# A vision-transformer tower on one NeuronCore: the pieces of an iteration issued in a new order

## The chip, the core and the metric

The kernel runs on one NeuronCore of a Trainium2 chip. The metric is the device time of one execution in microseconds (us). The kernel before took 5903.79 us, the median of 3 runs (5896.9 to 5905.69).

A core has five engines that run their own instruction streams in program order: PE (TensorE: matmuls and transposes), DVE (VectorE), ACT (ScalarE), POOL (GpSimd) and SP (SyncE, which here only issues DMAs). An engine waits for another only at an explicit semaphore wait, and everything behind the waiting instruction on that engine waits with it.

## The reference

64 images of 256 tokens pass through a token mixer, a 16-head attention with two kinds of weights, and a top-2 mixture of 8 experts. Cut to what matters here (the attention is where the change acts):

```
S       = Q K^T / sqrt(16)                     # 16 heads, 256 x 256 each, per image
W_tau   = softmax(S)                           # needs the row maximum first
W_sigma = 1 / ((1 + |S| / beta)^2 + t^2), rows normalised
f       = 0.5 * (W_tau V) + 0.5 * (W_sigma V)
x2      = layernorm(h + x1 + ln_w * norm(f Wo^T + bo) + ln_b)
route each token of x2 to 2 of 8 experts, expert MLP, combine
```

## The kernel before

The first part, the tower, goes over the 64 images (called batches) as a software pipeline: one iteration i of the loop works on six batches at once, i+3 (token mixer: `kv`, `q_tok`, `den`, `num`, `mix_out`, then the first layernorm), i+2 (x1, its Q and K projections, and their split in three bf16 parts), i+1 (V, row maxima), i (attention scores and weights), i-1 (end of the attention, `y_proj`, layernorms 2 and 3) and i-2 (routing). In each engine's `step` function the line `on(M, 0, ...)` issues a piece for batch i; A, B, X, M, C, D stand for i+3, i+2, i+1, i, i-1, i-2. The order in which the calls are written in `step` is the order of the instructions on that engine. Nothing else schedules. After the tower come the expert MLPs and the combine, which the change leaves alone.

The attention of one batch, in the order of its data:

- `part_low` (POOL, L1179) ends the split of Q and K into bf16 parts; `store_qk` (SP, L420) writes the parts to DRAM; `load_stacks` (SP, L435) reads them back as `q_stack` and `k_stack`, 96 partition rows each, six DMAs (384, 256 and 128 KB, twice). There are two stacks of each kind, by the parity of the batch, so the load of batch n waits for `sh_full` of batch n-2, its last shifted scores.
- `max_scores` (PE, L575), head by head: the scores of one head go to the single bank `b_ps`, `head_max` (DVE, L956) reduces them to `rmax`, and the next head waits for that (`mx_ready`). After the 16th, `max_parts` (DVE, L965 to L974), `max_transposed` (PE, L582) and `maxrow_copy` (ACT, L807) make the row of negative maxima, and `load_maxrow` (SP, L441) brings it by three 8 KB DMAs into three more partitions of `q_stack`.
- `raw(p)` (PE, L595, `raw_ps`) are the scores of head pair p; `magnitudes` (DVE, L981), `polynomial` (POOL, L1185 and L1189) and `cauchy_weights` (ACT) turn them into W_sigma. `shifted(p)` (PE, L595, `sh_ps`) are the scores minus their maxima: the same matmul with 99 rows of `q_stack`, so `shifted(0)` waits for `load_maxrow` (`maxrow_in`). `softmax_weights` (ACT, L814) exponentiates them.
- `weighted(t, kind)` (PE, L609) multiplies four heads' weights with V, `weighted_copy`, `weighted_transposed` and `norm_quad` normalise them.

The SP engine's order in an iteration is: `load_stacks(i+1)`, `load_x(i+4)`, `store_qk(i+2)`, `store_h2(i-1)`, `load_maxrow(i+1)`, `store_x2(i-1)`. Each but the last two waits for its own input, and all are issued in this order on one DMA queue.

Of the kernel before, what the change touches and what calls it, by code (L numbers as in the profile page):

```python
# [30 lines left out]
SROWS = 16 * len(PARTS_Q)  # L31
NPART = 3
# [148 lines left out]
def tower(nc, g):  # L181
# [9 lines left out]
    with ctx:  # L191
# [215 lines left out]
        with nc.Block() as block:  # L407
            @block.sync
            def _(sp):
# [42 lines left out]
                def step(i, nb):  # L452
                    if has(i + 1, nb):
                        load_stacks(i + 1)
                    if has(i + 4, nb) and i.c + 4 >= 2:
                        load_x(i + 4)
                    if has(i + 2, nb):
                        store_qk(i + 2)
                    if has(i + -1, nb):
                        store_h2(i + -1)  # L460
                    if has(i + 1, nb):
                        load_maxrow(i + 1)
                    if has(i + -1, nb):
                        store_x2(i + -1)
# [9 lines left out]
            def _(pe):  # L474
# [188 lines left out]

                def step(i, nb):
                    A, B, X, M, C, D = (has(i + d, nb) for d in (3, 2, 1, 0, -1, -2))

                    def maxima(*heads):
                        for h in heads:
                            if X:
                                max_scores(i + 1, h)  # L670

                    def raw(pair):
                        if M:
                            scores(i, pair, raw_ps, SROWS, "z_ready", "raw_full")

                    def raw_ahead():

                        if X:
                            scores(i + 1, 0, raw_ps, SROWS, "z_ready", "raw_full")

                    def shifted(pair):
                        if M:
                            scores(i, pair, sh_ps, SROWS + NPART, "p_ready", "sh_full")
# [4 lines left out]

                    on(C, -1, weighted_transposed, 2)
                    on(X, 1, project_v)  # L690
                    on(D, -2, x2_transposed)
                    raw(1)
                    shifted(0)
                    on(A, 3, kv, 0)
                    on(C, -1, weighted, 3, 0)
                    on(C, -1, weighted, 3, 1)
                    on(D, -2, logits)
                    on(C, -1, weighted_transposed, 3)
                    on(B, 2, x1_transposed)
                    raw(2)  # L700
                    shifted(1)
                    on(A, 3, kv, 1)
                    shifted(2)
                    on(D, -2, positions)
                    on(B, 2, project, 0)
                    raw(3)
                    on(A, 3, q_tok)
                    on(B, 2, project, 1)
                    maxima(0)
                    shifted(3)  # L710
                    maxima(1)
                    on(A, 3, den, 0)
                    on(A, 3, den, 1)
                    maxima(2)
                    raw(4)
                    maxima(3)
                    on(M, 0, weighted, 0, 0)
                    on(M, 0, weighted, 0, 1)
                    maxima(4)
                    on(C, -1, f_transposed)  # L720
                    shifted(4)
                    maxima(5)
                    on(M, 0, weighted_transposed, 0)
                    on(C, -1, y_proj, 0)
                    maxima(6)
                    raw(5)
                    maxima(7)
                    on(C, -1, y_proj, 1)
                    maxima(8)
                    on(A, 3, num, 0)  # L730
                    shifted(5)
                    maxima(9)
                    on(A, 3, num, 1)
                    maxima(10)
                    raw(6)
                    on(M, 0, weighted, 1, 0)
                    maxima(11)
                    on(M, 0, weighted, 1, 1)
                    maxima(12)
                    shifted(6)  # L740
                    raw(7)
                    maxima(13)
                    on(M, 0, weighted_transposed, 1)
                    on(A, 3, mix_out, 0)
                    maxima(14)
                    on(A, 3, mix_out, 1)
                    maxima(15)
                    on(X, 1, max_transposed)
                    shifted(7)
                    on(M, 0, weighted, 2, 0)  # L750
                    raw_ahead()
                    on(M, 0, weighted, 2, 1)

# [3 lines left out]
            def _(act):  # L757
# [84 lines left out]
                def step(i, nb):  # L842
                    A, B, X, M, C, D = (has(i + d, nb) for d in (3, 2, 1, 0, -1, -2))
# [4 lines left out]

                    on(C, -1, cauchy_weights, 7)
                    on(A, 3, ek_tile, 0)  # L850
                    on(M, 0, softmax_weights, 0)
# [3 lines left out]
                    on(C, -1, weighted_copy, 3)  # L855
                    if B:
                        copy_out(i + 2, a_ps, x1_t[i.par], "x1t_full", "x1t_ready", (("v_full", -1),))
                    on(M, 0, softmax_weights, 1)
                    on(M, 0, cauchy_weights, 0)
                    on(M, 0, softmax_weights, 2)  # L860
                    on(A, 3, ek_tile, 1)
                    on(M, 0, cauchy_weights, 1)
                    on(B, 2, qk_bias, 0)
                    on(A, 3, exp_minus_q)
                    on(M, 0, softmax_weights, 3)
                    on(B, 2, qk_bias, 1)
                    on(M, 0, cauchy_weights, 2)
                    on(M, 0, weighted_copy, 0)
                    on(M, 0, softmax_weights, 4)
                    if C:  # L870
                        copy_out(i + -1, t_ps, f_t, "ft_full", "ft_ready", (("y_full", 0),))
                    on(M, 0, cauchy_weights, 3)
                    on(A, 3, reciprocal)
                    on(M, 0, softmax_weights, 5)
                    on(M, 0, cauchy_weights, 4)
                    on(C, -1, rsqrt, 2, "yn_ready", 2)
                    on(M, 0, weighted_copy, 1)
                    on(M, 0, softmax_weights, 6)
                    on(M, 0, cauchy_weights, 5)
                    on(X, 1, maxrow_copy)  # L880
                    on(M, 0, softmax_weights, 7)
                    on(A, 3, rsqrt, 0, "hn_ready", 2)
                    on(M, 0, weighted_copy, 2)
                    on(C, -1, rsqrt, 3, "x2_ready", 2)
                    on(M, 0, cauchy_weights, 6)
# [5 lines left out]
            def _(dve):  # L891
# [177 lines left out]
                def step(i, nb):  # L1069
                    A, B, X, M, C, D = (has(i + d, nb) for d in (3, 2, 1, 0, -1, -2))  # L1070
                    last = (i.par + 1) % 2

                    def maxima(*heads):
                        for h in heads:
                            if X:
                                head_max(i + 1, h)
# [4 lines left out]

                    on(M, 0, magnitudes, 0)
                    on(C, -1, norm_quad, 2)
                    on(M, 0, magnitudes, 1)
                    on(A, 3, ekv_tile, 0)
                    on(B, 2, stats, 1, lambda lt: h1[:, lt, :], "h1_ready", 1, 1)
# [4 lines left out]
                    on(C, -1, norm_quad, 3)  # L1091
                    on(D, -2, choose)
                    on(M, 0, magnitudes, 2)
# [3 lines left out]
                    maxima(0, 1)  # L1097
                    on(D, -2, place)
                    on(B, 2, part_high)
                    maxima(2, 3)  # L1100

                    on(M, 0, magnitudes, 4)
                    on(A, 3, denominators)
                    maxima(4, 5)
                    on(M, 0, norm_quad, 0)
                    maxima(6)

                    on(M, 0, magnitudes, 5)
                    maxima(7)
                    on(C, -1, y_bias)  # L1110
                    maxima(8)
                    if C:
                        stats(i + -1, 2, lambda lt: yb[:, lt, :], "yb_ready", 1, 1)
                    maxima(9)
                    on(B, 2, part_mid)
                    maxima(10)

                    on(M, 0, magnitudes, 6)
                    maxima(11)
                    on(A, 3, mixed_values)  # L1120
                    maxima(12)
                    if C:
                        normalise(i + -1, 2, lambda lt: yb[:, lt, :], yn, "yn_ready", ("yw_ready",))
                    maxima(13)
                    on(M, 0, norm_quad, 1)
                    maxima(14, 15)
                    on(X, 1, max_parts)

                    on(M, 0, magnitudes, 7)
                    on(A, 3, stats, 0, a_half, "mix_full", 1, 1)  # L1130
                    if C:
                        stats(i + -1, 3, lambda lt: h2[last][:, lt, :], "h2_ready", 1, 1)
                    on(A, 3, normalise, 0, a_half, hn, "hn_ready", ("hg_ready",))
                    if C:
                        if has(i + -3, nb):
                            dve.wait_ge(x2_out[last], (i + -3).landed())
                        normalise(i + -1, 3, lambda lt: h2[last][:, lt, :], x2[last], "x2_ready", ("x2t_full",))
# [4 lines left out]
            def _(pool):  # L1142
# [66 lines left out]
                def step4(i, nb, ring):  # L1209

                    A, B, M, C, D = (has(i + d, nb) for d in (3, 2, 0, -1, -2))
                    for pair in range(nh // 2):
                        if M:
                            polynomial(i, pair)
# [532 lines left out]
```

## Time and profile before

| | |
|---|---|
| median of 3 runs | 5903.79 us |
| profiled execution | 5910.38 us, of which its span is 5908.3 us |
| PE busy | 4646.6 us (79% of the span) |
| DVE busy | 3699.0 us (63%) |
| ACT busy | 2979.7 us (50%) |
| POOL busy | 2808.1 us (48%) |
| DMA moved | 360.04 MB, mean 61 GB/s |

A busy time is the sum over one engine's instructions; what the kernel loses is in the idle stretches between them, and a row of the timeline says in brackets how long the engine had been idle before it and what ended that. "b_ps <- k_stack,q_stack" reads: writes `b_ps`, reads the other two. Names are without buffer numbers. PEclk is the share of its full clock that PE was granted.

### The profile page before, as it was taken

The page shows a single profiled execution, that of the slowest core. Times are in us where ns is not written, and L with a number is a line of the kernel's source. Part 1 is how long each engine was busy: PE and PEld are TensorE (multiplying, and loading weights), DVE is VectorE, ACT ScalarE, POOL GpSimd, SP SyncE. Part 2 cuts the span into 40 slices and gives each one's busy share as a digit, 9 for nine tenths or more (in the row PEclk, how much of TensorE's full clock was granted, in tenths as well). Part 3 has the DMA queues.
Part 4 walks back from the last instruction along what each step waited for, and adds up shares of the span by engine and source line. Part 5 has one row for each costly group of instructions (what it writes and reads, how often), then busy time and mean ns, then how long its engine had stood idle before and what let it go on. Part 6 is the DMA issues. An engine that isn't in the chain of part 4 may idle for free. (4 is left out here: it accounts for less than half of the span.)

```text
span 5908.3 us, 105034 instructions
## 1 busy us (share of the span) xinstructions
PE 4646.6 (79%) x32960; PEld 3471.8 (59%) x32960; DVE 3699.0 (63%) x7861; ACT 2979.7 (50%) x4753; POOL 2808.1 (48%) x2506
## 2 busy tenths in 40 slices
PE   5888788888888888888888878865999999999300
PEld 4555555555555555555555555535999999999300
DVE  3677667677676767676676767754555555555322
ACT  1766666666666676666666666661222222222000
POOL 2555555555555555555555555542222222222466
PEclk7988888888888989898888889877999999999655
DMA  2221222212122222212122221212111111111466
GB/s 59 50 59 44 57 52 51 57 45 61 46 54 55 51 58 51 58 47 59 46 55 53 51 58 47 58 28 77 59 52 54 62 58 63 44 49 46 120 177 169
DMA packets 199035, 360.04 MB, mean 61 GB/s; under 512 B 36324, under 2 KB 156518, under 8 KB 185446
## 3 DMA queue, kind: packets, MB, share of 16 engines
q1 hardware_dynamic: 165990, 290.14, 18.2%
q0 software_dynamic: 32768, 67.29, 4.6%
q14 instruction: 236, 1.93, 0.1%
q8 instruction: 41, 0.67, 0.1%
HBM read 220.87 MB, written 135.00 MB: 60 GB/s over the span
## 5 line engine op out<-in xcount | busy, mean ns | idle before, releaser
L956 DVE TENSOR_REDUCE rmax<-b_ps 128x2 f32<-128x512 f32 x1024 | 701.5, 685 | 460.6 <-PE b_ps L575 455.7
L1185 POOL TENSOR_TENSOR zb<-z_sb,b 128x512 f32<-128x512 f32 x512 | 533.5, 1042 | 792.2 <-DVE z_sb L981 790.4
L1572 ACT ACTIVATE h_f<-h_ps 128x512 f32<-128x512 f32 x512 | 305.3, 599 | 962.6 <-PE h_ps L1540 946.7
L981 DVE TENSOR_SCALAR z_sb<-raw_ps 128x1024 int32<-128x1024 int32 x512 | 623.2, 1217 | 264.9 <-PE raw_ps L595 194.7
L814 ACT ACTIVATE p_sb<-sh_ps 128x1024 f32<-128x1024 f32 x512 | 522.6, 1021 | 407.1 <-PE sh_ps L595 404.0
L1189 POOL TENSOR_TENSOR u_sb<-zb,z_sb 128x512 f32<-128x512 f32 x512 | 650.8, 1271 | 128.8 <-POOL zb L1185 120.2
L575 PE MATMUL b_ps<-k_stack,q_stack 96*128 96x256 bf16 x2048 | 405.3, 280 | 242.9 <-DVE rmax L956 199.6
L1552 PE MATMUL o_ps<-w_hi,ht_hi 128*128 128x256 f32 x2048 | 571.1, 279 | 0.0
L1552 PE MATMUL o_ps<-w_hi,ht_lo 128*128 128x256 f32 x2048 | 565.7, 276 | 0.0
L1552 PE MATMUL o_ps<-w_lo,ht_hi 128*128 128x256 f32 x2048 | 565.5, 276 | 0.0
L834 ACT ACTIVATE g_sb<-u_sb 128x1024 f32<-128x1024 f32 x512 | 541.2, 1057 | 16.2
L1499 POOL TENSOR_TENSOR w_lo<-w_raw,w_hi (+1 forms) x64 | 95.2, 1492 | 867.0 <-ACT w_hi L1565 867.0
L575 PEld LDWEIGHTS b_ps<-k_stack,q_stack 96*128 96x128 bf16 x2048 | 146.7, 98 | 526.9 <-DVE rmax L956 399.0
L595 PE MATMUL raw_ps<-q_stack,k_stack 96*128 96x256 bf16 x2048 | 361.4, 306 | 63.0 <-DVE z_sb L981 61.3
L1540 PE MATMUL h_ps<-xt_hi,w_lo 128*128 128x512 f32 x1024 | 404.3, 395 | 0.0
L1540 PE MATMUL h_ps<-xt_lo,w_hi 128*128 128x512 f32 x1024 | 402.4, 393 | 0.0
L1540 PE MATMUL h_ps<-xt_hi,w_hi 128*128 128x512 f32 x1024 | 398.8, 389 | 2.1 <-DVE xt_lo L1595 2.1
L1552 PEld LDWEIGHTS o_ps<-w_hi,ht_lo 128*128 128x128 f32 x2048 | 384.7, 188 | 0.0
L1552 PEld LDWEIGHTS o_ps<-w_hi,ht_hi 128*128 128x128 f32 x2048 | 384.6, 188 | 0.0
L1552 PEld LDWEIGHTS o_ps<-w_lo,ht_hi 128*128 128x128 f32 x2048 | 384.5, 188 | 0.0
L822 ACT ACTIVATE u_sb<-z_sb,b 128x512 f32<-128x512 f32 x512 | 366.1, 715 | 0.0
L1605 DVE TENSOR_TENSOR ht_lo<-h_f,ht_hi 128x512 fp32r<-128x512 f32 x512 | 354.4, 692 | 17.7
(186 smaller groups left out, 10925.4 us busy)
## 6 DMA issues: line engine op xcount, KB each, us to landing
qk_dram<-qkp SPq DMA_DIRECT2D x384, 128.0 KB
eo_dram<-eo SPq DMA_DIRECT2D x64, 512.0 KB, 2.6
q_stack<-qk_dram SPq DMA_DIRECT2D x64, 384.0 KB
k_stack<-qk_dram SPq DMA_DIRECT2D x64, 384.0 KB
xb<-in_x SPq DMA_DIRECT2D x64, 256.0 KB, 18.7
q_stack<-qk_dram SPq DMA_DIRECT2D x64, 256.0 KB
k_stack<-qk_dram SPq DMA_DIRECT2D x64, 256.0 KB
h_dram<-h SPq DMA_DIRECT2D x64, 256.0 KB, 2.2
```

What stands on the lines that cost most here:

```text
L575: mm = pe.matmul(b_ps[:, lt * 256:lt * 256 + 256], q_stack[b][0:SROWS, slot(h), lt * P:lt * P + P], k_stack[b][0:SROWS, slot(h), :], start ...
L595: mm = pe.matmul(ps[:, j, mt, :], k_stack[b][0:nrows, slot(2 * pair + j), mt * P:mt * P + P], q_stack[b][0:nrows, slot(2 * pair + j), :], ...
L814: act.activation(dst.rearrange("p j m n -> p (j m n)"), sh_ps[:, :, :, :].rearrange("p j m n -> p (j m n)"), ACT.Exp, scale=SC).then_inc(s ...
L822: act.activation(u_sb[b][:, 0, :], z_sb[b][:, 0, :], ACT.Square, bias=b4[:, h:h + 1])\
L834: act.activation(dst.rearrange("p j m n -> p (j m n)"), u_sb[b][:, :, :].rearrange("p j n -> p (j n)"), ACT.Exp, scale=-1.0).then_inc(s["g ...
L956: dve.tensor_reduce(rmax[:, slot(h), :], b_ps[:, :].rearrange("p (l m) -> p l m", l=2), AX, ALU.max)\
L981: dve.tensor_scalar(z_sb[b][:, :, :].rearrange("p j n -> p (j n)").bitcast(I32), raw_ps[:, :, :, :].rearrange("p j m n -> p (j m n)").bitc ...
L1185: pool.tensor_tensor(zb[:, :], z_sb[b][:, 1, :], b8[:, h:h + 1].broadcast_to((P, 512)), ALU.add)\
L1189: pool.tensor_tensor(u_sb[b][:, 1, :], zb[:, :], z_sb[b][:, 1, :], ALU.mult).then_inc(s["u_pool"], 1)
L1540: mm = pe.matmul(h_ps[f % 4][:, :], w[:, piece, col:col + P], v[q.b][:, dk, :], start=(dk == 0 and n == 0), stop=(dk == 1 and n == 2))
L1552: mm = pe.matmul(o_ps[:, j, :], v[q.b][:, f, j * P:j * P + P], w[:, piece, col:col + 256], start=(f == 0 and n == 0), stop=(f == fts - 1 a ...
L1605: dve.tensor_tensor(ht_lo[q.b][:, f, :], h_f[f % 2][:, :], ht_hi[q.b][:, f, :], ALU.subtract)\
```

## The change

No instruction is added or taken away, apart from a few register instructions of the loop. All five engines get a new order of the same pieces, and several functions move by one iteration against the others (among them `y_bias` and layernorms 2 and 3 on DVE and ACT from C to D, `mix_out` and layernorm 0 from A to B, `residual` and `remainder` on POOL from B to A, and the maxima of heads 12 to 15 on PE from X to M). Cut to its core:

```diff
@@ SP @@
                 def step(i, nb):
-                    if has(i + 1, nb):
-                        load_stacks(i + 1)
                     if has(i + 4, nb) and i.c + 4 >= 2:
                         load_x(i + 4)
                     if has(i + 2, nb):
                         store_qk(i + 2)
+                    if has(i + 2, nb):
+                        load_stacks(i + 2)
                     if has(i + -1, nb):
                         store_h2(i + -1)
@@ PE @@
+                    on(M, 0, max_scores, 12)
...
+                    on(X, 1, max_scores, 0)
...
+                    on(X, 1, max_scores, 11)
@@ DVE @@
-                    on(C, -1, y_bias)
+                    on(D, -2, y_bias)
@@ POOL @@
+                    on(M, 0, polynomial, 4)
+                    on(B, 2, part_low)
...
+                    on(X, 1, polynomial, 3)
+                    on(A, 3, remainder)
```

The SP engine, before: one iteration of its DMAs, from the stacks of one batch to those of the next. `q_stack0` and `q_stack1` are the stacks of even and odd batches, `mrow` is the row of maxima, and what an instruction waits for stands in brackets.

```order
L435 DMA q_stack1<-qk_dram1 48x1x4096 [waits sh_full,qk_out1]
L435 DMA q_stack1<-qk_dram1 32x1x4096
...
L413 DMA xb0<-in_x 64x1024 [waits mix_full]
L420 DMA qk_dram0<-qkp 8x16x512 [waits stack_in0,part_l]
L420 DMA qk_dram0<-qkp 8x16x512 x5
L446 DMA h2_dram<-h2_1 128x2x256 [waits h2_ready]
L441 DMA q_stack1<-mrow 1x16x256 [waits mt_ready]
L441 DMA q_stack1<-mrow 1x16x256 x2
L450 DMA x2_dram<-x2_1 128x2x256 [waits x2_ready]
L435 DMA q_stack0<-qk_dram0 48x1x4096 [waits sh_full,qk_out0]
```

The row of maxima of the odd batch goes out first, then `store_x2`, then the stacks of the next, even batch.

The SP engine now, over the same stretch:

```order
L420 DMA qk_dram0<-qkp 8x16x512 [waits stack_in0,part_l]
L420 DMA qk_dram0<-qkp 8x16x512 x5
L435 DMA q_stack0<-qk_dram0 48x1x4096 [waits sh_full,qk_out0]
L435 DMA q_stack0<-qk_dram0 32x1x4096
...
L446 DMA h2_dram<-h2_1 128x2x256 [waits h2_ready]
L441 DMA q_stack1<-mrow 1x16x256 [waits mt_ready]
L441 DMA q_stack1<-mrow 1x16x256 x2
L450 DMA x2_dram<-x2_1 128x2x256 [waits x2_ready]
L413 DMA xb1<-in_x 64x1024 [waits mix_full]
```

The stacks of the even batch now go out in front of `store_h2` and of the odd batch's row of maxima, right behind the `store_qk` whose data they read. (Of the six L435 rows two stand here.)

PE before, from `shifted(7)` of one batch (the first row) to `shifted(0)` of the next (the last but one):

```order
L595 MATMUL sh_ps<-q_stack,k_stack 128x256 x4
L609 MATMUL pv_ps<-p_sb,v_sb 32x256 x8
L595 MATMUL raw_ps<-q_stack,k_stack 128x256 x4
L609 MATMUL pv_ps<-g_sb,v_sb 32x256 x8
L619 MATMUL pv_ps<-ident,f_sb 128x128 x4
L563 MATMUL b_ps<-wva,x_t 128x256 x4
L532 MATMUL t_ps<-ident,x_1 128x128 x4
L595 MATMUL raw_ps<-q_stack,k_stack 128x256 x4
L595 MATMUL sh_ps<-q_stack,k_stack 128x256 x4
L484 MATMUL a_ps<-wkv_sb,xb 128x128 x4
```

PE now, from `shifted(7)` of one batch to `shifted(0)` of the next and one piece beyond:

```order
L595 MATMUL sh_ps<-q_stack,k_stack 128x256 x4
L595 MATMUL raw_ps<-q_stack,k_stack 128x256 x4
L609 MATMUL pv_ps<-p_sb,v_sb 32x256 x8
L609 MATMUL pv_ps<-g_sb,v_sb 32x256 x8
L582 MATMUL b_ps<-identb,mparts 48x128 x2
L619 MATMUL pv_ps<-ident,f_sb 128x128 x4
L563 MATMUL b_ps<-wva,x_t 128x256 x4
L595 MATMUL raw_ps<-q_stack,k_stack 128x256 x4
L484 MATMUL a_ps<-wkv_sb,xb 128x128 x4
L532 MATMUL t_ps<-ident,x_1 128x128 x4
L609 MATMUL pv_ps<-p_sb,v_sb 32x256 x8
L595 MATMUL sh_ps<-q_stack,k_stack 128x256 x4
```

Three pieces have moved in between the two: the transpose of the maxima (L582, before it stood in front of `shifted(7)`), one `kv` (L484) and one `weighted` (L609). The 16 maxima, which stood in one half of the iteration, now stand from the third piece behind `shifted(1)` to the next iteration's `shifted(7)`.

## Rows read from the trace of the kernel before

**Rows 1.** Sums by stretch (first row: columns), the steady tower and its dense half.
```profile
core 0: us, PE busy (x) PEld busy (x) DVE busy (x) ACT busy (x) POOL busy (x), PEclk, DMA share, GB/s
2033.00:2061.60 28.60, 22.66 (x189) 15.54 (x187) 24.47 (x50) 19.59 (x29) 17.68 (x14) 1.00 0.12 37
150.00:3900.00 3750.00, 3033.82 (x22406) 2041.11 (x22404) 2641.10 (x5842) 2537.58 (x4021) 2111.35 (x1724) 0.89 0.22 53
```
**Rows 2.** Instructions on the tile mparts: once per batch, first and last start.
```profile
L974 DVE TENSOR_TENSOR mparts<-nmr,mparts x64: 301/301/304, 131.0 to 3923.8; 128x32 bf16<-128x32 f32 x64
```
**Rows 3.** Timeline of PE: start us, us, instruction, idle before and its releaser.
```profile
2003.12 0.61 PE L595 MATMUL sh_ps<-q_stack,k_stack 99*128 99x256 bf16 x4
...
2010.65 0.60 PE L532 MATMUL t_ps<-ident,x 128*128 128x128 f32 x4
2011.53 0.61 PE L595 MATMUL raw_ps<-q_stack,k_stack 96*128 96x256 bf16 x4 [0.28 <-DVE z_sb L981]
2011.98 0.60 PE L595 MATMUL sh_ps<-q_stack,k_stack 99*128 99x256 bf16 x4
...
2032.73 0.39 PE L575 MATMUL b_ps<-k_stack,q_stack 96*128 96x256 bf16 x2 [0.96 <-DMA k_stack<-qk_dram]
...
2061.60 0.27 PE L582 MATMUL b_ps<-identb,mparts 128*48 128x128 bf16 x2 [2.20 <-DVE mparts L974]
```
**Rows 4.** Timeline of DVE: layernorm 3 that store_x2 waits for, part_mid.
```profile
2008.90 1.44 DVE L929 TENSOR_SCALAR x<-h,mv,rs 128x256 f32<-128x256 f32 x2 [2.12 <-issue]
...
2049.32 1.70 DVE L943 CAST qkp<-qkr 128x1024 bf16<-128x1024 f32 x1
```
**Rows 5.** Waits of SP and of PE by releaser: us in total, times, longest.
```profile
SPq L73 <- DVE x L929: 258.6, 56, 5.1
PEld b_ps L575 <- DMA k_stack<-qk_dram: 45.1, 27, 7.8
```
**Rows 6.** DMA issues: line, count, KB each, median us from issue to landing.
```profile
q_stack<-qk_dram SPq DMA_DIRECT2D x64, 384.0 KB
xb<-in_x SPq DMA_DIRECT2D x64, 256.0 KB, 18.7
h_dram<-h SPq DMA_DIRECT2D x64, 256.0 KB, 2.2
q_stack<-mrow SPq DMA_DIRECT2D x192, 8.0 KB, 1.9
```
**Rows 7.** Sums by stretch, while a batch's stacks are loaded.
```profile
2008.00:2013.00 5.00, 4.29 (x30) 3.72 (x31) 4.03 (x7) 4.94 (x10) 2.63 (x3) 1.00 0.16 57
2013.00:2018.00 5.00, 4.09 (x49) 2.57 (x48) 3.45 (x9) 4.32 (x8) 1.32 (x2) 1.00 0.80 146
...
2028.00:2033.00 5.00, 4.04 (x24) 2.54 (x23) 1.23 (x1) 1.43 (x3) 2.30 (x2) 0.97 0.09 34
```
**Rows 8.** The first batch: part_low on POOL, then PE's first maximum.
```profile
69.15 2.12 POOL L1179 TENSOR_TENSOR qkp<-qkr,qkp 128x1024 bf16<-128x1024 f32 x1 [0.81 <-DVE qkp L943]
...
100.04 0.61 PE L575 MATMUL b_ps<-k_stack,q_stack 96*128 96x256 bf16 x2 [7.42 <-DMA k_stack<-qk_dram]
```
**Rows 9.** Sums by stretch: PE between shifted(7) and shifted(0); PE after the first wait.
```profile
2003.66:2011.98 8.32, 7.33 (x58) 4.18 (x58) 6.04 (x16) 5.68 (x12) 5.08 (x5) 0.79 0.07 25
...
100.00:107.00 7.00, 5.38 (x16) 3.26 (x16) 2.68 (x4) 0.00 (x0) 2.12 (x1) 0.50 0.01 3
```
**Rows 10.** Timeline of PE: a kv and a weighted at full clock.
```profile
2012.42 1.06 PE L484 MATMUL a_ps<-wkv_sb,xb 65*128 65x128 f32 x8
2013.40 1.07 PE L609 MATMUL pv_ps<-p_sb,v_sb 128*32 128x256 f32 x16
```

More of the change, by code:

```diff
@@ L662, in positions, with raw_scores, shifted_scores @@
                     pe.matmul(t_ps[:, 2 * c:3 * c], ones_b[:, :], h1_, start=False, stop=True).then_inc(s["lc_full"], 1)
+                def raw_scores(n, pair):
+                    scores(n, pair, raw_ps, SROWS, "z_ready", "raw_full")
+                def shifted_scores(n, pair):
+                    scores(n, pair, sh_ps, SROWS + NPART, "p_ready", "sh_full")
                 def step(i, nb):
                     A, B, X, M, C, D = (has(i + d, nb) for d in (3, 2, 1, 0, -1, -2))
[L667 to L683, printed above, removed]
                     def on(there, d, what, *args):
@@ L687, in on @@
                             what(i + d, *args)
+                    on(C, -1, shifted_scores, 5)
+                    on(C, -1, weighted, 1, 1)
+                    on(C, -1, raw_scores, 6)
+                    on(M, 0, max_scores, 12)
+                    on(B, 2, mix_out, 0)
+                    on(M, 0, max_scores, 13)
+                    on(C, -1, weighted_transposed, 1)
+                    on(C, -1, raw_scores, 7)
+                    on(M, 0, max_scores, 14)
+                    on(C, -1, shifted_scores, 6)
@@ L689, in step @@
+                    on(M, 0, max_scores, 15)
+                    on(B, 2, mix_out, 1)
+                    on(C, -1, shifted_scores, 7)
+                    on(M, 0, raw_scores, 0)
+                    on(C, -1, weighted, 2, 0)
+                    on(C, -1, weighted, 2, 1)
+                    on(M, 0, max_transposed)
                     on(C, -1, weighted_transposed, 2)
                     on(X, 1, project_v)
+                    on(M, 0, raw_scores, 1)
+                    on(A, 3, kv, 0)
@@ L711, in step @@
[L711 to L719, printed above, removed]
+                    on(X, 1, max_scores, 2)
+                    on(M, 0, shifted_scores, 3)
+                    on(M, 0, raw_scores, 3)
+                    on(X, 1, max_scores, 3)
@@ new lines, in step @@
+                    on(A, 3, den, 0)
+                    on(M, 0, weighted, 0, 0)
+                    on(A, 3, den, 1)
+                    on(X, 1, max_scores, 4)
+                    on(M, 0, weighted, 0, 1)
+                    on(X, 1, max_scores, 5)
+                    on(B, 2, project, 1)
+                    on(X, 1, max_scores, 6)
+                    on(M, 0, raw_scores, 4)
+                    on(A, 3, num, 0)
+                    on(M, 0, shifted_scores, 4)
+                    on(X, 1, max_scores, 7)
@@ L720, in step @@
+                    on(M, 0, raw_scores, 5)
+                    on(X, 1, max_scores, 8)
+                    on(M, 0, weighted_transposed, 0)
                     on(C, -1, f_transposed)
-                    shifted(4)
-                    maxima(5)
-                    on(M, 0, weighted_transposed, 0)
+                    on(X, 1, max_scores, 9)
+                    on(A, 3, num, 1)
+                    on(M, 0, weighted, 1, 0)
+                    on(X, 1, max_scores, 10)
                     on(C, -1, y_proj, 0)
-                    maxima(6)
@@ L741, in step @@
[L741 to L752, printed above, removed]
+                    on(X, 1, max_scores, 11)
@@ L842, in step @@
                 def step(i, nb):
-                    A, B, X, M, C, D = (has(i + d, nb) for d in (3, 2, 1, 0, -1, -2))
+                    A, B, M, C, D = (has(i + d, nb) for d in (3, 2, 0, -1, -2))
                     def on(there, d, what, *args):
@@ L1090, in step @@
                     on(X, 1, v_bias)
-                    on(C, -1, norm_quad, 3)
                     on(D, -2, choose)
-                    on(M, 0, magnitudes, 2)
+                    on(X, 1, head_max, 0)
                     on(D, -2, count)
                     on(A, 3, ekv_tile, 1)
-                    on(M, 0, magnitudes, 3)
-                    maxima(0, 1)
-                    on(D, -2, place)
+                    on(M, 0, magnitudes, 2)
+                    on(X, 1, head_max, 1)
+                    on(C, -1, norm_quad, 3)
@@ L1099, in step @@
+                    on(X, 1, head_max, 2)
+                    on(D, -2, place)
+                    on(X, 1, head_max, 3)
+                    on(X, 1, head_max, 4)
+                    on(M, 0, magnitudes, 3)
+                    on(X, 1, head_max, 5)
+                    on(A, 3, denominators)
+                    on(X, 1, head_max, 6)
+                    on(M, 0, magnitudes, 4)
+                    on(X, 1, head_max, 7)
                     on(B, 2, part_high)
-                    maxima(2, 3)
@@ L1102, in step @@
[L1102 to L1104 removed]
+                    on(X, 1, head_max, 8)
                     on(M, 0, norm_quad, 0)
[L1106 to L1114 removed]
@@ L1115, in step @@
[L1115 to L1137, printed above, removed]
+                    on(X, 1, head_max, 9)
@@ L1209, in step4, with on @@
                 def step4(i, nb, ring):
[L1211 to L1214, printed above, removed]
-                        if pair == 0 and B:
-                            residual(i + 2, (ring + 2) % 4)
-                        if pair == 3 and B:
-                            remainder(i + 2)
-                        if pair == 4 and D:
-                            scatter(i + -2)
-                        if pair == 5 and B:
-                            part_low(i + 2)
-                        if pair == 6 and C:
-                            attention_norm(i + -1, (ring + 3) % 4)
-                        if pair == 7 and A:
-                            mixer_norm(i + 3)
+                    A, B, X, M, C, D = (has(i + d, nb) for d in (3, 2, 1, 0, -1, -2))
+                    def on(there, d, what, *args):
+                        if there:
+                            what(i + d, *args)
+                    on(M, 0, polynomial, 4)
+                    on(B, 2, part_low)
+                    on(M, 0, polynomial, 5)
+                    on(M, 0, polynomial, 6)
+                    on(C, -1, attention_norm, (ring + 3) % 4)
+                    on(M, 0, polynomial, 7)
+                    on(A, 3, mixer_norm)
+                    on(X, 1, polynomial, 0)
+                    on(A, 3, residual, (ring + 3) % 4)
+                    on(X, 1, polynomial, 1)
+                    on(D, -2, scatter)
+                    on(X, 1, polynomial, 2)
+                    on(X, 1, polynomial, 3)
+                    on(A, 3, remainder)
                 pool_turns(pool, nb, step4)
```

101 lines of the change are left out of this document (53 added, 48 removed).

## The prediction

> **What bounds the kernel now.** I read the sums by stretch first, then the recurrence of one instruction, then one iteration on PE's timeline, and last the DMA views. The sums show where an iteration's time is: between 150 and 3900 us PE is busy 3033.82 of 3750 us, DVE 2641.1, ACT 2537.6, POOL 2111.4 [rows 1]. No engine is full. The 64 starts of L974, from 131.0 to 3923.8 us, lie 3792.8 / 63 = 60.2 us apart: that is one iteration [rows 2]. So of each 60.2 us PE is busy 0.809 * 60.2 = 48.7 and DVE 42.4.
>
> On PE's timeline the iteration has two halves. From 2003.1 to 2032.7 there are no maxima, and in that half the granted clock falls for a while (0.79 between the two shifted scores [rows 9]). From 2032.73 to 2061.60 all 16 maxima pass through the one bank, at full clock, with PE busy 22.66 of 28.60 us, a share of 0.79 [rows 1, 3].
>
> The first maximum at 2032.73 ended a wait of 0.96 us for `k_stack`; over the tower such a wait came 27 times in 64 [rows 3, 5]. So a chain through the DMA queue is about as long as the iteration itself: layernorm 3 ends on DVE at 2008.90 + 1.44 = 2010.34, SP issues `store_x2`, which it had waited for 56 times [rows 4, 5], then the six stack loads, and 22.4 us after DVE's end (2032.73 - 2010.34) PE can take the first maximum. The DMA share in between goes from 0.80 down to 0.09: the load's tail runs on few DMA engines, but until it ends the stacks are not there [rows 7]. The first batch shows the same chain alone: 28.8 us from the end of `part_low` (69.15 + 2.12) to the first maximum (100.04), with PE idle 7.42 us before it [rows 8]; that includes the store.
>
> **The change, part by part.** No piece is added or removed, so the work of each engine stays: 48.7 us on PE, 42.4 on DVE. What changes is who waits for whom.
>
> *SP.* `load_stacks` now stands in front of `load_maxrow`, not behind it. In steady state SP issues the stacks of batch j+1, then `store_h2`, then the maxima of batch j. The stacks' load still waits for the last shifted scores of batch j-1, because the buffer has the same parity. The row of maxima is needed by `shifted(0)` of batch j, and PE stops there until it has landed.
>
> How long it takes to land behind the stacks is in the issue view: `load_x`, 256 KB, today stands directly behind the stack loads and lands 18.7 us after its issue. `store_h2` has the same size, stands elsewhere, and lands after 2.2 us; the maxima's row, three DMAs of 8 KB, after 1.9 us [rows 6]. So a transfer put behind the stacks waits for the stacks, about 17 us, whatever its own size. I take it that the row of maxima will wait so too, since it goes over the same queue.
>
> The Trainium skill, "DMA: Bandwidth & Descriptors", section "Queues, rings and completion order", says that each DMA engine takes the descriptors of its ring in order, but that completion is not FIFO per issuing engine: a small DMA that uses few rings can be done before a large one in front of it. By the first half the row waits as `load_x` does, which the 18.7 us bear out; by the second it could slip past, and that would be the first rival below. The section "Why a DMA increments its semaphore by 16 and not by 1" would let a copy of 16 rows, as these are, run on all 16 engines, and so meet the slowest; no row here shows it for these three DMAs.
>
> That closes a new loop, once per iteration: `shifted(7)` of batch j-1 -> stacks of j+1 -> maxima's row of j -> `shifted(0)` of j -> ... -> `shifted(7)` of j. Its DMA part I take from the old chain, 22.4 us from the releasing instruction's end to PE's next matmul; the old one had `store_x2` in front of the stacks and the new one has `store_h2` between stacks and row, equal in size, so I exchange the one for the other. (By the first batch's 28.8 us, counted from `part_low`, the stacks land at about the same time: `part_mid` takes 1.70 us, `part_low` 2.12, and both stand early in the iteration beside the last maxima [rows 4, 8].)
>
> *PE.* The rest of the loop is PE's way from `shifted(0)` to `shifted(7)`. Between `shifted(7)` and the next `shifted(0)` the old order has 7.33 us of PE work [rows 9]; the new one puts the maxima's transpose (0.27 [rows 3]), a `kv` (1.06) and a `weighted` (1.07) there too [rows 10], together 9.7 us. Those run beside the load, so PE then stands for about 22.4 - 9.7 = 12.7 us in every iteration. All the rest, 48.7 - 9.7 = 39.0 us of busy time at the mean clock of 0.89, must come after it, the 16 maxima and their DVE reductions included. Bounds for that stretch:
> - if PE never waits and has the old mean clock: 39.0 us, an iteration of 22.4 + 39.0 = 61.4;
> - at full clock the same work is 39.0 * 0.89 = 34.7 us; with the busy share of the old dense half, 0.79, it takes 43.8, an iteration of 66.2;
> - never waiting and at full clock: 34.7, an iteration of 57.1;
> - waiting as in the dense half, at the old mean clock: 39.0 / 0.79 = 49.2, an iteration of 71.6.
>
> I take 64.0, between the first two. That PE has no waits at all is unlikely, since each maximum still needs its reduction out of the one bank, and the routing and layernorms hang between; that it has as many as in the dense half is less likely than there, since the maxima now stand further apart with other work between them, which is the gain of the new order.
>
> *DVE, ACT, POOL.* Spreading the maxima takes nothing off DVE's 42.4 us. About a third of them (magnitudes 7, 0 and 1, layernorms, the parts of the maxima, a `norm_quad`) comes before `shifted(0)` in the new order and is hidden by PE's 12.7 us; the other 28 fit beside PE's 39. Moving `y_bias` with layernorms 2 and 3, `residual` and `remainder` by one iteration changes no amount, and their consumers still stand behind them. I cost these edits at nothing: the cover is PE's stretch, and if it were gone DVE's 28 us plus the 22.4 would still be only 50. POOL's and ACT's own totals, 33.9 and 40.7 us of an iteration by [rows 1], lie below as well.
>
> **The sum.** 64.0 - 60.2 = 3.8 us more per iteration. The loop closes 62 times: at the first batch the row waits for the second batch's stacks and at the last there are no stacks in front, and I let these two cancel. 62 * 3.8 = 236 us. The profiled execution took 5910.4 us, so 6146; it lies 6.6 us above the median of 3, so 6140 for the median. Everything after the tower is untouched.
>
> **Rivals.**
> - *The row is not held up by the stacks.* For it: 8 KB against 1.5 MB, and it needs the queue's order to hold on each DMA engine. Against it: `load_x`. Then PE passes `shifted(0)` and stops at the first maximum of j+1, some 6.2 us of PE work later (three scores, two transposes, a `kv`, a `weighted` and the logits, at 0.6 and 1.06 us [rows 3, 10]). Of 39.0 us 32.8 are left behind the load: 55.2 packed, 22.4 + 32.8 * 0.89 / 0.79 = 59.4 dense, middle 57.3, 2.9 less per iteration: 5910 - 180 = 5730, 5724 for the median. This is the faster side; it decides from the moment the row lands within 9.7 us of `shifted(7)`.
> - *The loop closes as I say, but PE packs better behind it.* After 12.7 us of rest all else has caught up, so PE may run nearly without waits at full clock. Between 57.1 and 61.4 us: 5712 to 5980; equal to before at 60.2, that is with 37.8 us from `shifted(0)` to `shifted(7)`. For it: maxima spread over the iteration. Against: DVE's chain of routing and reductions also starts only at `shifted(0)`, and PE's first microseconds will be slow, as after the first batch's wait of 7.42 us, when the clock stood at 0.50 for the next 7 us with PE busy 5.38 of them [rows 8, 9].
> - *The clock makes it worse.* PE stands 12.7 us each time; if the clock stays at its lower level (1.2 GHz) for long behind each rest, the iteration goes to 68.2 to 71.6 us: 6400 to 6610. For it the same row; against it, the old first half, where it fell only to 0.79 over one stretch.
>
> **How the numbers follow.** The forecast, iterations of 61.4 to 68.2 us, gets 0.72, and its own range is 5980 to 6400. The row slipping past gets 0.08, better packing 0.10 (0.06 of it faster, 0.02 each equal and slower), the clock 0.10. The range 5980 to 6400 leaves out the first rival, half of the second and most of the third, about 0.2. A measurement of this kernel can tell about 0.2% (12 us, or 0.2 us per iteration) from no change. Faster 0.14, same 0.03, slower 0.83.
>
> **What would show it.** In the profile after: PE idle some 12 us before the first `sh_ps` matmul of each batch, with "DMA q_stack <- mrow" as its releaser, which has no such row today; the issue-to-landing time of `mrow` up from 1.9 us to 15 or more, that of `load_x` no shorter by itself; no wait of the first maximum for `k_stack`; and L974 64 us apart. I am wrong if `mrow` still lands in 2 to 5 us, or if PE's stretch from `shifted(0)` to `shifted(7)` is under 38 us.

## The result and the profile after

The changed kernel takes 6389.01 us, the median of 4 runs (6383.7 to 6397.94), where the kernel before took 5904.74 (5896.9 to 5913.44) beside it. The ratio is 1.0821, with a 95% interval of 1.0802 to 1.0841: it is 8.2% slower. The direction was forecast, and the time lies inside the range, but the loss is 484 us against a forecast of 236.

The profiled execution has a span of 6381.7 us, 473.4 more than before. As in [rows 2], the start of one instruction per batch gives the iteration (L962 here is L974 of the kernel before):

```profile
L962 DVE TENSOR_TENSOR mparts<-nmr,mparts x64: 301/302/307, 136.8 to 4409.2; 128x32 bf16<-128x32 f32 x64
```

(4409.2 - 136.8) / 63 = 67.8 us, 7.6 more than the 60.2 before; 62 * 7.6 = 471 us. So the whole loss is in the tower's iterations. The sums by stretch (columns as in [rows 1]) show one iteration from `shifted(7)` on, then the load in finer steps, then the steady tower:

```profile
2041.00:2051.00 10.00, 7.21 (x74) 5.22 (x78) 8.52 (x26) 7.59 (x15) 7.16 (x6) 1.00 0.69 134
2051.00:2067.00 16.00, 0.80 (x17) 0.24 (x10) 2.33 (x5) 0.85 (x3) 10.03 (x10) 0.64 0.26 66
2067.00:2079.00 12.00, 12.00 (x67) 8.92 (x68) 3.91 (x18) 6.05 (x9) 0.00 (x0) 0.50 0.00 0
2079.00:2108.00 29.00, 26.69 (x208) 17.98 (x206) 25.11 (x47) 25.04 (x39) 16.34 (x13) 0.99 0.08 24
...
2047.00:2052.00 5.00, 4.75 (x42) 3.60 (x40) 4.86 (x12) 4.59 (x10) 4.35 (x4) 1.00 0.97 198
2052.00:2057.00 5.00, 0.00 (x0) 0.00 (x0) 1.33 (x3) 0.00 (x0) 3.79 (x4) 0.85 0.37 82
2057.00:2063.00 6.00, 0.00 (x0) 0.00 (x0) 0.00 (x0) 0.00 (x0) 4.66 (x6) 0.50 0.15 56
2063.00:2067.00 4.00, 0.05 (x1) 0.05 (x2) 0.00 (x0) 0.00 (x0) 0.85 (x1) 0.50 0.08 10
...
170.00:4400.00 4230.00, 2987.32 (x22511) 2073.64 (x22509) 2556.99 (x5860) 2542.82 (x4035) 2119.88 (x1728) 0.82 0.19 47
```

In the second row three engines nearly stand still: PE is busy 0.80 of 16 us, ACT 0.85, DVE 2.33; POOL still works, 10.03 us. Meanwhile the DMA share falls from 0.97 to 0.15 and 0.08, which is 16 * 0.15 = 2.4 and 16 * 0.08 = 1.3 of the 16 DMA engines, the same tail as in [rows 7]. PE's timeline of this stretch, and SP's, tell who waits for what (start us, us, instruction, idle before and its releaser). PE's first:

```profile
2040.37 0.60 PE L595 MATMUL sh_ps<-q_stack,k_stack 99*128 99x256 bf16 x4
...
2046.17 0.27 PE L582 MATMUL b_ps<-identb,mparts 128*48 128x128 bf16 x2 [2.27 <-DVE mparts L962]
...
2066.95 1.04 PE L595 MATMUL sh_ps<-q_stack,k_stack 99*128 99x256 bf16 x4 [15.20 <-DMA q_stack<-mrow]
...
2076.66 0.63 PE L575 MATMUL b_ps<-k_stack,q_stack 96*128 96x256 bf16 x2
```

And SP's, the DMAs that it issues:

```profile
2041.29 1.94 SPq L435 DMA_DIRECT2D q_stack<-qk_dram  x3
2043.28 1.34 SPq L435 DMA_DIRECT2D k_stack<-qk_dram  x3
2045.11 0.42 SPq L446 DMA_DIRECT2D h_dram<-h  x1
2047.03 1.86 SPq L441 DMA_DIRECT2D q_stack<-mrow  x3
```

SP issues the stacks right after `shifted(7)` ends at 2040.97, then `store_h2`, then the row at 2047.03. PE gets the row at 2066.95, 19.9 us after its issue. The first maximum then passes at 2076.66 without a wait. Over the whole run, the waits (us in total, times, longest) say the same:

```profile
PE sh_ps L595 <- DMA q_stack<-mrow: 967.5, 63, 22.8
```

The DMA issues of this kernel (count, KB each, median us from issue to landing) answer to [rows 6]:

```profile
xb<-in_x SPq DMA_DIRECT2D x64, 256.0 KB, 19.1
...
h_dram<-h SPq DMA_DIRECT2D x64, 256.0 KB, 20.8
x_dram<-x SPq DMA_DIRECT2D x64, 256.0 KB, 19.3
...
q_stack<-mrow SPq DMA_DIRECT2D x192, 8.0 KB, 5.0
```

967.5 / 63 = 15.4 us of PE's wait per batch, in all but one of them. `store_h2`, which landed after 2.2 us [rows 6], now takes 20.8. The 5.0 of the row is a median over single DMAs. Its three DMAs count on one semaphore: in the iteration above 39 of their 48 increments come by 2052.5, and the last nine between 2058.9 and 2066.9. The view doesn't show the landing that matters; PE's wait does.

### The profile page after: what moved, and what is told of

It reads as the page before. It is cut to its first block and busy times, and to the rows that moved or that the text cites. A ratio compares the mean times of both kernels' runs of the same rounds, so it can differ in the third digit from the quotient of the medians.

```text
span 6381.7 us, 105132 instructions
## 1 busy us (share of the span) xinstructions
PE 4586.2 (72%) x32960; PEld 3497.6 (55%) x32960; DVE 3605.5 (56%) x7861; ACT 2974.4 (47%) x4753; POOL 2811.7 (44%) x2506
## 5 line engine op out<-in xcount | busy, mean ns | idle before, releaser
L595 PE MATMUL sh_ps<-q_stack,k_stack 99*128 99x256 bf16 x2048 | 391.7, 325 | 979.9 <-DMA q_stack<-mrow 967.5
L595 PEld LDWEIGHTS sh_ps<-q_stack,k_stack 99*128 99x128 bf16 x2048 | 217.3, 112 | 1082.8 <-issue 566.4
L828 ACT ACTIVATE f_sb<-pv_ps 128x512 f32<-128x512 f32 x256 | 151.8, 593 | 1181.4 <-PE pv_ps L609 1181.4
L937 DVE TENSOR_TENSOR v_sb<-b_ps,row_bv 128x512 f32<-128x512 f32 x64 | 44.3, 692 | 1042.9 <-PE pv_ps L609 1042.9
L575 PE MATMUL b_ps<-k_stack,q_stack 96*128 96x256 bf16 x2048 | 420.2, 288 | 164.2 <-DVE rmax L944 150.9
L813 ACT ACTIVATE u_sb<-u_sb,c 128x512 f32<-128x512 f32 x512 | 365.8, 714 | 80.7 <-POOL u_sb L1173 76.7
## 6 DMA issues: line engine op xcount, KB each, us to landing
xb<-in_x SPq DMA_DIRECT2D x64, 256.0 KB, 19.1
h_dram<-h SPq DMA_DIRECT2D x64, 256.0 KB, 20.8
```

The source lines that it names most:

```text
L575: mm = pe.matmul(b_ps[:, lt * 256:lt * 256 + 256], q_stack[b][0:SROWS, slot(h), lt * P:lt * P + P], k_stack[b][0:SROWS, slot(h), :], start ...
L595: mm = pe.matmul(ps[:, j, mt, :], k_stack[b][0:nrows, slot(2 * pair + j), mt * P:mt * P + P], q_stack[b][0:nrows, slot(2 * pair + j), :], ...
L813: act.activation(u_sb[b][:, 1, :], u_sb[b][:, 1, :], ACT.Ln, bias=c16[:, h + 1:h + 2])\
```

## The experiments

In this section the loop is cut in two, as means over batches 8 to 57 worked out from each trace: A from the end of `shifted(7)` to the start of the next `shifted(0)`, B from there to the end of its `shifted(7)`. Before: A 9.2, B 51.4. After: A 25.5, B 42.5. The first four have one run each; the kernel before took 5913.98 us on their chip.

**e1: the row in front of `store_h2`.**

```diff
+                    if has(i + 1, nb):
+                        load_maxrow(i + 1)
                     if has(i + -1, nb):
                         store_h2(i + -1)
-                    if has(i + 1, nb):
-                        load_maxrow(i + 1)
```

> The changed kernel with one swap on SP: load_maxrow in front of store_h2, both still behind the stack loads. Theory Q (the queue): what holds shifted(0) is the row of maxima in the DMA queue behind the stacks and behind store_h2; in the changed kernel's trace the row landed 3.8 us after the stacks, of which store_h2's share is about 3.3. So some 3 us per iteration should go: L974 65 us apart instead of 67.8, the wait of sh_ps for mrow 12 us each instead of 15.4, about 6200 us. Rival R (the order): the new order of the pieces on PE and DVE and PE's lower mean clock (0.82 against 0.89 in the tower) cost the time, and PE's wait for the row only shows time that would be lost elsewhere: within 20 us of 6389.

Measured: 6279.75 us, 109 less than after; A is 23.4, 2.1 shorter, and B 42.9. The wait stays, with less in it:

```profile
PE sh_ps L595 <- DMA q_stack<-mrow: 843.6, 63, 22.2
```

So `store_h2` between stacks and row costs about 2 us per iteration; the stacks in front of both are the next suspect.

**e2: the row in front of the stacks.** SP's step is `load_x`, `store_qk`, `store_h2`, `load_maxrow`, `load_stacks`, `store_x2`.

```diff
-                    if has(i + 2, nb):
-                        load_stacks(i + 2)
                     if has(i + -1, nb):
                         store_h2(i + -1)
                     if has(i + 1, nb):
                         load_maxrow(i + 1)
+                    if has(i + 2, nb):
+                        load_stacks(i + 2)
```

> The changed kernel with the SP order store_qk, store_h2, load_maxrow, load_stacks, store_x2: the row of maxima in front of the stacks, the stacks still in front of store_x2. Theory Q: the row lands in about 2 us and the wait of sh_ps for mrow is gone; the stacks now start only after maxrow_copy, some 6 us later than in the changed kernel, and PE waits for them at the first maximum instead. From maxrow_copy's end to the stacks' landing about 22 us, from the first maximum to the next maxrow_copy about 38: an iteration of 60, about 5900 us. Rival R: still above 6250, since the order of PE, DVE, ACT and POOL is unchanged.

Measured: 6286.06 us, far from the 5900 of the theory that the row's place makes the loss. The row now lands after 1.9 us, and A is 10.5. But the wait has moved to the first maximum, as the waits show:

```profile
PE b_ps L575 <- DMA k_stack<-qk_dram: 1050.7, 64, 22.3
```

One such wait on PE's timeline:

```profile
2079.32 0.60 PE L595 MATMUL sh_ps<-q_stack,k_stack 99*128 99x256 bf16 x4
2080.79 0.60 PE L595 MATMUL raw_ps<-q_stack,k_stack 96*128 96x256 bf16 x4
2095.69 0.61 PE L575 MATMUL b_ps<-k_stack,q_stack 96*128 96x256 bf16 x2 [14.29 <-DMA k_stack<-qk_dram]
```

1050.7 / 64 = 16.4 us per batch, about as much as the row's 15.4. B is 56.2, this wait included. The first maximum comes 32.3 us behind `shifted(7)` on average; without the wait it would have come some 16 behind it (32.3 - 16.4). In the kernel before it comes 30.5 behind, with little waiting [rows 5].

**e3: the new order with SP's old step**, and **e4: the old order with SP's new step.** They take the change apart: e3 is the changed kernel with `load_stacks(i + 1)` first in SP's step, e4 the kernel before with

```diff
-                    if has(i + 1, nb):
-                        load_stacks(i + 1)
...
+                    if has(i + 2, nb):
+                        load_stacks(i + 2)
```

> The changed kernel with the SP order of the kernel before, the other four engines in their new order. Theory Q: no wait for the row of maxima; the stacks wait for store_x2 and so for layernorm 3, about 2 us later than in the run with the row first: an iteration of 61 to 63, 5960 to 6080 us. Rival R: above 6250.

> The kernel before with only SP's order changed as in the change. Theory Q: the loop shifted(7) to stacks to row to shifted(0) now costs 25.5 us where the old one has 9.2, and the old order's stretch from shifted(0) to shifted(7) is 51.4 us, perhaps 3 to 6 less without its own wait for the stacks: an iteration of 71 to 77, 6550 to 6950 us, slower than the whole change. Rival R: SP's order alone changes little, below 6050.

Measured: e3 6335.18, e4 6804.46 us. SP's move alone costs 890 us on the old order (6804 - 5914), but only 54 on the new one (6389 - 6335). And the new order of the other engines, with SP untouched, costs 421 by itself; my 5960 to 6080 for e3 was wrong. In e3 the wait is that of e2:

```profile
PE b_ps L575 <- DMA k_stack<-qk_dram: 1087.6, 64, 24.6
```

In e4 it is that of after:

```profile
PE sh_ps L595 <- DMA q_stack<-mrow: 757.4, 63, 18.6
```

In all five kernels with a wait, the load of the stacks sits in the loop; only its consumer differs. The load itself, from the start of its first 8 KB packet to that of its last, takes 19.3 us before, 19.1 after and 19.0 in e1. In e2 and e3 it takes 22.1 and 21.9; the runs don't show why, and at 64 batches these 2.6 to 2.8 us are, as an estimate, some 170 of the 421 us of e3. That makes its length the next suspect, and the DMA shares of 0.15 and 0.08 say that its end runs on two or three engines.

**e5 and e6: a load spread over more engines**, in the changed kernel (e5) and in the one before (e6). Two of the six DMAs of `load_stacks` write the same 16 rows 3 and 2 times by a repeated dimension; here each copy is a DMA of its own. The bytes stay the same.

```diff
-STACK_DMAS = len(RUNS_Q + RUNS_K)
+STACK_DMAS = sum(times for _, _, times in RUNS_Q + RUNS_K)
...
-                            if times > 1:
-                                src = src.rearrange("(t r) m -> t r m", t=1).broadcast_to((times, dh, nh * ltok))
-                            width = dh * parts * times
-                            sp.dma_start(stack[row:row + width, :, :].rearrange("r h n -> r (h n)"), src).then_inc(stack_in[b], 16)
-                            row += width
+                            width = dh * parts
+                            for _ in range(times):
+                                sp.dma_start(stack[row:row + width, :, :].rearrange("r h n -> r (h n)"), src).then_inc(stack_in[b], 16)
+                                row += width
```

> The changed kernel with the two repeated parts of q_stack loaded by separate DMAs of 16 rows (3 for the first part, 2 for the second) instead of one DMA each with a repeat dimension of 3 and 2; same bytes, same order. In the traces the load's last 9 us run on two or three DMA engines. Theory S: the load ends some 9 us earlier, and the iteration shrinks by the same: L974 59 us apart, about 5830 us. Rival R: the load's length does not matter, within 60 us of 6389.

> The kernel before with the same edit of the load and nothing else. Theory S: the old order has 29 us between shifted(7) and the first maximum, so a shorter load removes only the waits for k_stack (45 us in all) and the chain through store_x2: 20 to 120 us faster, 5790 to 5890 us. If the load bound the old iteration too, it would lose about 9 us per iteration, 5350 us.

Measured: e5 5634.39 us (5606.39 to 5648.99), ratio to before 0.9515 (0.9478 to 0.9551); e6 5852.9 (5825.82 to 5867.32), ratio 0.9887 (0.985 to 0.9923). The load takes 9.65 us in both. In the changed kernel A falls from 25.5 to 14.0 and B stays (41.9): 755 us less, where the same edit gives the kernel before 1.1%. The wait for the row in e5:

```profile
PE sh_ps L594 <- DMA q_stack<-mrow: 238.3, 63, 6.0
```

Its DMA issues:

```profile
xb<-in_x SPq DMA_DIRECT2D x64, 256.0 KB, 6.1
...
h_dram<-h SPq DMA_DIRECT2D x64, 256.0 KB, 8.6
```

The row's wait is 238.3 / 63 = 3.8 us instead of 15.4. So the length of the load makes the wait, and the transfers behind it (`load_x`, `store_h2`) shrink with it. The rival on record, that the new order of the other engines costs the time by itself, had fitted e2 and e3 (above 6250); it put e5 within 60 us of 6389 and e7 (below) above 6200, and e5's 5634 on the same order rules it out. The Trainium skill, "DMA: Bandwidth & Descriptors", section "Why a DMA increments its semaphore by 16 and not by 1", says that a DMA uses the largest number of engines up to 16 that divides the slowest dimension of its source and that of its destination, and the lowest-numbered ones. An estimate by it: repeats of 3 and 2 put 16 rows on each of 3 and 2 engines, so that two engines get 39 of the 192 packets, where an even split gives 12. The landings agree: in the iteration shown 13 of the 16 increments of `store_h2` come by 2051.5 and the other three at 2058.71, 2062.01 and 2066.36. In each of 46 stores of the changed kernel exactly three of 16 come late so, and in none of 46 in e5. The size agrees less well: 39 packets against 12 is a factor of three, and the load is halved. No view here names the engines.

**e7 and e8: the row on ACT's queue**, with the long load (e7) and with e5's edit (e8). SP no longer issues the row; ACT does, behind the activation that writes it.

```diff
-                    if has(i + 1, nb):
-                        load_maxrow(i + 1)
...
+                    need(act, s["mt_ready"], n.before(1, 1))
+                    for part in range(NPART):
+                        act.dma_start(q_stack[n.par][SROWS + part:SROWS + part + 1, :, :],
+                                      mrow[part * nh:part * nh + nh, :]).then_inc(maxrow_in[n.par], 16)
```

> The changed kernel with the three small DMAs of the row of maxima issued by ACT, right behind maxrow_copy, on ACT's own DMA queue; SP keeps the new order without them. The run with the row in front of the stacks only moved PE's wait to the first maximum (14.3 us), because the stacks then started 9.4 us after shifted(7) instead of 1.9. Theory S (the stack load is in the loop, wherever the wait shows): with the stacks early and the row past them, shifted(0) waits no more, and PE waits at the first maximum until about 22.5 us after shifted(7); from there to the next shifted(7) 34.4 us as in that run: an iteration of 57, about 5700 us, faster than the kernel before. Rival R (the new order of PE, DVE, ACT and POOL costs the time, with its lower clock): above 6200. Rival V (ACT's queue shares the busy DMA engines, so the row lands late all the same): mrow still 15 us or more, about 6390.

> The changed kernel with both edits: the row on ACT's queue and the stacks spread over the DMA engines. Theory S: the stacks land about 13 us after shifted(7), before PE has done its 18 us of work up to the first maximum, so no wait for a DMA is left; what remains is PE's and DVE's own time, 18 and 34 us: an iteration of 51 to 54, 5350 to 5530 us. Rival R: above 5900.

Measured: e7 5768.98 us (5762.15 to 5785.4), ratio 0.9742 (0.9703 to 0.9781), near the expected 5700; e8 5633.64 (5629.11 to 5640.13), ratio 0.9508 (0.9473 to 0.9543), above the expected 5350 to 5530. The row isn't free on a queue of its own. The wait for it in e7:

```profile
PE sh_ps L593 <- DMA q_stack<-mrow: 283.0, 63, 6.4
```

And in e8:

```profile
PE sh_ps L592 <- DMA q_stack<-mrow: 173.8, 63, 6.0
```

A is 15.8 and 14.0, not the 9 to 10 us of PE's work. With the short load, another queue gains nothing over SP's (e5's A is 14.0 too). The same page's section "Queues, rings and completion order" says that a DMA engine takes the rows of its queues in turn, packet by packet. That agrees with a row that still waits, but less; no run here shows the turns themselves.

**e9 and e10: SP's old step with the short load**, e3 and e4 with the edit of e5.

> The changed kernel with SP's order of the kernel before (as in e3) and the stacks spread over the DMA engines (as in e5). Theory S: the stacks start some 10 us after shifted(7) and now take 9.7 instead of 19: they land about 21.5 us after it, where PE by its own work reaches the first maximum after 18, and from there 34 us to shifted(7): an iteration of 55 to 56, 5600 to 5660 us, so with a short load SP's order hardly matters to the new order of the engines. Rival W (the row behind the stacks costs something also when the load is short): 100 us or more below the 5634 of the run with the changed SP order, 5530 or less.

> The kernel before with SP's order changed as in the change (as in e4) and the stacks spread (as in e5): the old order of the other four engines. Theory S: 14 us from shifted(7) to shifted(0), as in e5, where the old order needs 8.8, and 50.6 us from there to shifted(7): an iteration of 64.6, about 6170 us. If the old order of the engines had gained as much as the new one, it would be at 5650.

Measured: e9 5582.78 us (5578.66 to 5583.57), ratio 0.9472 (0.9454 to 0.949), a little under the expected 5600 to 5660 and faster than both kernels; e10 6310.9 (6301.31 to 6342.29), ratio 1.0727 (1.069 to 1.0763), 140 us more than expected. In e9 the first maximum still waits, 339.4 / 64 = 5.3 us per batch:

```profile
PE b_ps L574 <- DMA k_stack<-qk_dram: 339.4, 64, 7.4
```

All eight combinations, in us. The kernel before took 5924.5 us beside e5 to e8 and 5893.59 beside e9 and e10, and the ratios above are to these:

| order of the engines | SP's step | long load (19 to 22 us) | short load (9.65 us) |
|---|---|---|---|
| old | old | 5905 (before) | 5853 (e6) |
| old | new | 6804 (e4) | 6311 (e10) |
| new | old | 6335 (e3) | 5583 (e9) |
| new | new | 6389 (after) | 5634 (e5) |

With the short load the new order gains 270 us with SP's old step; with the long one it loses 430. The new SP step loses clearly on the old order. On the new order it loses about 1% with the long load, where e3 is a single run; with the short one the ratios of e5 and e9 differ by 0.4% and their intervals overlap, so a loss is not shown there.

## Why the prediction was right and wrong

**What it had right.** The loop `shifted(7)`, stacks, row, `shifted(0)` closes as described, in 63 batches. The row waits for the stacks, `store_h2` and `load_x` with it, and behind the first batch the first maximum no longer waits for `k_stack`. PE was to stand 12.7 us; it stands 15.4.

**The step that was mis-sized.** It is the loop's DMA part, 22.4 us, where I exchanged `store_x2` for `store_h2`, "equal in size". It measured 25.5. Equal in size is not equal in place: `store_x2` stood in front of the load and landed there after 2.2 us. In the old iteration 22.4 us held 2.7 from layernorm 3's end to the first packet (the load starts 9.3 us behind `shifted(7)` on average, so at about 2003.7 + 9.3 = 2013.0), 19.3 of load and little else. `store_h2` stands behind the load's tail. In the iteration shown the first stack packet starts at 2042.86, the last stack DMA completes at 2063.07, `store_h2` at 2066.36 and the row at 2066.91: 3.8 us behind the stacks. [rows 6] had said so: `load_x` lands in 18.7 us behind the stacks, `store_h2` in 2.2 away from them. I used these rows for the row of maxima and not for the store. Over batches 10 to 57 the 25.5 are 1.8 us from `shifted(7)` to the first packet, 20.3 until the last DMA of the stacks completes, and 3.5 from there to `shifted(0)`. In the kernel before the stacks complete 20.0 us behind their first packet, so what was missing from the 22.4 is the last part. In e1, with the row in front of the store, that part is 0.7, which bears it out; the stacks complete 0.6 later there, and A falls by 2.1.

The second term is PE's stretch from `shifted(0)` to `shifted(7)`: 42.5 against the 41.6 I took. Together 3.1 + 0.9 = 4.0 us, and the forecast's 3.8 and these make 7.8, where the iteration shows 7.6.

**The stretch was nearly right, in part by luck.** I took 41.6 us for 39.0 of work, a busy share of 0.94 that no row gave, at the old mean clock of 0.89. Over batches 8 to 57 PE is busy 40.1 of the 42.5 us, the same share, at a mean clock of 0.86. So nearly all of B is PE's own work. It is 1.1 us more than I took, and what PE does beside the load is less, 8.2 instead of 9.7; how much of this is the clock is not taken apart. In the iteration shown PE is busy for all of the first 12 us, at a granted clock of 0.50, the lower level, after a stretch with PE nearly idle; then 26.69 of 29 us, a share of 0.92, at 0.99. The rival in which the clock makes it worse is at most a small part of the missing 248 us (484 - 236): in e5 and e8, with waits of 3.8 and 2.8 us before `shifted(0)`, the first 10 us still get a mean of 0.59 and 0.61 (0.53 after), and B is 41.9 and 42.3.

**What it had wrong about the cause.** I put all the loss on SP's move and cost the other edits at nothing. e3 shows that the new order loses 421 us with SP untouched. In the old order the first maximum comes some 29 to 30 us behind `shifted(7)`, and the load, over by 9.3 + 19.3 = 28.6, just fits; the 27 waits of [rows 5] show how narrowly. In the new order PE would be there after some 16. That is a cover taken away, and I didn't price it. It did not show in the changed kernel, where SP's move puts the wait in front of `shifted(0)` instead. The first rival assumed that a row on time would bring 5724; only a second queue came near (e7, 5769), while e2, with the row on time in SP's own queue, took 6286, since its load starts 9.4 us behind `shifted(7)` instead of 1.8 and takes 22.1.

**The views to watch.** I said that the row's issue-to-landing time would rise to 15 or more, and that I'd be wrong at 2 to 5. It shows 5.0, and the mechanism is there all the same. The median of single DMAs on one semaphore was the wrong view; the wait of `sh_ps` was the right one.

## What to carry to other kernels

Before a new order is judged, measure how long its slowest transfer takes from the release of its buffer to its consumer, and how much work stands between the two in the new order. Where that work is shorter than the transfer, the engine waits, at whichever consumer comes first. Here a transfer moved behind a load that runs on few DMA engines waited for the rest of that load even at 8 KB, and a store of 256 KB in between added 2 us more. Where the DMA share sinks to a tenth while PE waits, split the load first: here that alone turned the same order from 8.2% slower to 4.9% faster than the kernel before, and with SP's old step to 5.3%.

## What was not expected of the hardware

- The same bytes in nine DMAs instead of six load in 9.65 us instead of 19.3; the only ones split are the two with a repeated dimension of 3 and 2. Behind the long load three of 16 increments of a store come late, behind the short one none.
- A 256 KB store behind that load lands after 20.8 us, after 8.6 behind the short one, and after 2.2 elsewhere.
- The row of maxima on ACT's queue, with nothing in front of it there, lands after a median of 5.4 us (e7) and 7.4 (e8), against 1.9 on SP's queue with no load in front. These are medians of single DMAs again; by PE's waits, 4.5 us in e7 and 2.8 in e8, the order of the two is the other way round. The issues of e7:

```profile
q_stack<-mrow ACTq DMA_DIRECT2D x192, 8.0 KB, 5.4
```

And of e8:

```profile
q_stack<-mrow ACTq DMA_DIRECT2D x192, 8.0 KB, 7.4
```
